# Order of the first pair's work in a fused cross-attention and expert kernel: x ahead of ctx, idle TensorE products before it, and two ctx loads on another queue

**Profiler page.** The page is one execution under the profiler, slowest core; times in us unless marked ns, Lnnn a source line. Parts: engine busy times, 40 slices in busy tenths (PEclk is TensorE's granted clock), DMA queues, the critical chain, the costliest instruction groups (busy, mean ns, idle before and its releaser), DMA issues.

```text
span 411.4 us, 11000 instructions
## 1 busy us (share of the span) xinstructions
PE 376.3 (91%) x3754; PEld 358.3 (87%) x3755; DVE 303.2 (74%) x688; ACT 259.7 (63%) x479; POOL 183.3 (45%) x166
## 2 busy tenths in 40 slices
PE   2899986899999998779999999999999999999895
PEld 1789975888988987459899999999999999999795
DVE  6699987889889888687937658393856739297684
ACT  4389977988888889988515345361535436150795
POOL 3256676877877777658350402205050310500244
PEclk9999997999999999779999999999999999999998
DMA  7547999567858571003068431405033230300022
GB/s 231 169 138 215 276 263 269 159 164 184 212 166 190 162 250 36 32 6 104 0 173 203 144 104 61 143 0 197 7 102 102 91 113 2 100 1 0 25 91 90
DMA packets 44082, 51.18 MB, mean 124 GB/s; under 512 B 3638, under 2 KB 37908, under 8 KB 44052
## 3 DMA queue, kind: packets, MB, share of 16 engines
q1 hardware_dynamic: 42420, 49.22, 41.0%
q10 hardware_dynamic: 1632, 1.57, 1.3%
HBM read 36.95 MB, written 8.45 MB: 110 GB/s over the span
## 4 chain that ended last, share of the span: by engine, by line
PE 67%; DVE 16%; ACT 7%; issue 6%; DMA 1%; POOL 1%; DVEq 1%; ACTq 0%; SPq 0%; POOLq 0%
PE ps L1352 17%; PE ps L1356 17%; PE ps L1354 17%; DVE mneg L1040 5%; PE ps L1422 3%; PE ps L1614 2%; PE ps L1691 2%; PE ps L1707 2%; PE ps L1460 1%; PE ps L1461 1%; ACT yrow_hi L947 1%; PE ps L1523 1%; ACT p L784 1%; DMA wraw<-in_L_xattn_Wk_dram 1%; DVE xn L1004 1%
## 5 line engine op out<-in xcount | busy, mean ns | idle before, releaser
L637 POOL TENSOR_TENSOR w_lo<-w1raw,w_hi 128x2048 fp32r<-128x2048 f32 x7 | 36.4, 5201 | 119.4 <-ACT w_hi L865 119.4
L612 POOL TENSOR_TENSOR p_lo<-p,p_hi 128x512 f16<-128x512 f32 x64 | 74.4, 1169 | 21.4 <-ACT p_hi L792 21.1
L922 ACT ACTIVATE h<-ps,const_t 128x528 f32<-128x528 f32 x64 | 44.8, 700 | 39.6 <-PE ps L1356 35.4
L1352 PE MATMUL ps<-xs_hi,w_hi 128*128 128x264 f32 x256 | 52.7, 284 | 1.2 <-ACT h L922 1.0
L1352 PE MATMUL ps<-h_hi,w_hi 128*128 128x264 f32 x256 | 52.8, 288 | 0.0
L1354 PE MATMUL ps<-xs_lo,w_hi 128*128 128x264 f32 x256 | 52.5, 284 | 0.0
L1356 PE MATMUL ps<-xs_hi,w_lo 128*128 128x264 f32 x256 | 52.5, 283 | 0.0
L870 ACT ACTIVATE w_hi<-w2raw 128x2048 fp32r<-128x2048 f32 x8 | 15.4, 1919 | 58.8 <-PE ps L1356 58.8
L1356 PE MATMUL ps<-h_hi,w_lo 128*128 128x264 f32 x256 | 52.1, 285 | 0.0
L1354 PE MATMUL ps<-h_lo,w_hi 128*128 128x264 f32 x256 | 52.1, 285 | 0.0
L1324 DVE TENSOR_SCALAR xsel<-ps,const_t 128x528 f32 (+1 forms) x16 | 12.3, 767 | 52.2 <-PE ps L1356 52.2
(11 more groups left out here) (201 smaller groups left out, 1034.9 us busy)
## 6 DMA issues: line engine op xcount, KB each, us to landing
w1raw<-in_L_ffn_w_dram SPq DMA_DIRECT2D x8, 1024.0 KB, 4.8
w2raw<-in_L_ffn_w_dram SPq DMA_DIRECT2D x8, 1024.0 KB, 5.3
vring<-vparts SPq DMA_DIRECT2D x8, 400.0 KB, 3.6
qk_scratch<-qparts SPq DMA_DIRECT2D x16, 192.0 KB, 2.7
qk_scratch<-kparts SPq DMA_DIRECT2D x16, 192.0 KB, 2.5
qst<-qk_scratch SPq DMA_DIRECT2D x16, 192.0 KB, 3.1
kst<-qk_scratch SPq DMA_DIRECT2D x16, 192.0 KB, 3.6
hot_t<-rank_rows SPq DMA_DIRECT2D x8, 264.0 KB
```

The lines of the kernel that those rows point to most:

```text
L612: pool.tensor_tensor(p_lo[r][:, heads, :], p32[:, g], p_hi[r][:, heads, :], ALU.subtract).then_inc(plo_ready, 1)
L637: pool.tensor_tensor(w1_lo[:], w1raw[:], f32(w1_hi[:]), ALU.subtract).then_inc(w1lo_ready, W1_PIECES)
L922: act.activation(h32[m % 2][:], ps[:, 2 * (m % 2):2 * (m % 2) + 2, 0:HALF], ACT.Gelu, bias=b1_col(e, m)).then_inc(gelu_done, 1)
L1352: pe.matmul(outs[j], hi, rhs_hi[j], start=first, stop=False)
```

**Timings so far.**

- time of the kernel, median of 3: 413.09 us (413.05 to 414.25)
- the profiled execution's own time: 413.13 us
- its span in the profile: 411.4 us
- PE busy (TensorE products): 376.3 us, 91%
- DVE busy (VectorE): 303.2 us, 74%
- ACT busy (ScalarE): 259.7 us, 63%
- POOL busy (GpSimd): 183.3 us, 45%
- chain that ended last: PE 67%, DVE 16%, ACT 7%, issue 6%

**Reference program.**

```python
Q = layernorm(x) @ Wq + bq;  K = ctx @ Wk + bk;  V = ctx @ Wv + bv      # 16 heads
attn = softmax(Q @ K.T / sqrt(16));  x = x + tanh(g_xattn) * ((attn @ V) @ Wo + bo)
n = layernorm(x)
scores = softmax(n @ router_w.T);  gate_vals, sel = top_k(scores_t, 33)
h = gelu(n[sel] @ w1 + b1);  y = (h @ w2 + b2) * gate_vals
out = x + tanh(g_ffn) * scatter_add(y at sel)
```

**Modification.** Five things change together. TensorE makes 20 idle products of 128 columns (to bank 5, which nothing reads) before its first transpose and 4 after the last. x is turned before ctx, and ScalarE copies the turned x before it cuts Wk, and the turned ctx before it cuts Wv; VectorE makes x's low part first, and ctx's after the biases are sorted. q's products wait for x's low part alone, k's for ctx's. The transposes of the biases come between q's and k's products. SyncE's load of x rows 4 to 15 is cut in two (4 to 7, 8 to 15), and SyncE, in place of ScalarE, loads ctx of the third pair between the two and ctx of the fourth ahead of the stores.

```diff
@@ -303,7 +303,7 @@
     dve_step, pool_step = sem("dve_step"), sem("pool_step")
 
     passed = sem("passed")
-    x_landed = [sem(f"x_landed{r}") for r in range(3)]
+    x_landed = [sem(f"x_landed{r}") for r in range(4)]
     c_landed = [sem(f"c_landed{r}") for r in range(2)]
     ln_stats, ln_std, xn_ready = sem("ln_stats"), sem("ln_std"), sem("xn_ready")
     tx_done, tc_done = sem("tx_done"), sem("tc_done")
@@ -429,7 +429,9 @@
         load_w(2, Wv)
         load_x(1, 2, 4)
         load_ctx(sp, 0, 1)
-        load_x(2, 4, NB)
+        load_x(2, 4, 8)
+        load_ctx(sp, 1, 0)
+        load_x(3, 8, NB)
         load_w(3, Wo)
         sp.dma_start(const_rows[0:NE * MH, :], b1.rearrange("e (m p) -> (e m) p", p=P)).then_inc(small_landed, 16)
         sp.dma_start(const_rows[NE * MH:NCONST, :], b2.rearrange("e (k p) -> (e k) p", p=P)).then_inc(small_landed, 16)
@@ -452,6 +454,7 @@
             sp.dma_start(vring[n][:].rearrange("p c h w -> p (c h w)"),
                          vparts[:, bass.ds(4 * i + 2 * n, 2)].rearrange("p c h w -> p (c h w)")).then_inc(ring_landed[n], 16)
 
+        load_ctx(sp, 1, 1)
         store(0, 0)
         store(0, 1)
         store(1, 0)
@@ -728,18 +731,18 @@
         act.activation(table_of[:, 0:1], eps[:], ACT.Sqrt)
         high_w(0)
         ln_root(0, 0)
+        high_in(0, 0, 0)
         high_w(1)
         high_in(0, 0, 1)
-        high_in(0, 0, 0)
+        high_w(2)
         ln_root(0, 1)
-        high_w(2)
         act.wait_ge(bias_ready, 1)
         act.wait_ge(consts_ready, 1)
 
         def stage_a(i):
             last = is_known(i) and i == NP // 2 - 1
             for r in range(2):
-                if not last:
+                if not last and not (is_known(i) and i == 0):
                     load_ctx(act, i + 1, r)
                 if not (last and r):
                     high_in(i + r, 1 - r, 1)
@@ -981,7 +984,7 @@
         def stats_in(i, r):
             p = 2 * i + r
 
-            dve.wait_ge(x_landed[min(p, 2) if is_known(p) else 2], 16)
+            dve.wait_ge(x_landed[(0, 1, 2, 2)[p] if is_known(p) and p < 4 else 3], 16)
             rows = rows_in(i, r)
             dve.bn_stats(stats[:, 0, :], rows[0])
             return step.mark(dve.bn_stats(stats[:, 1, :], rows[1]))
@@ -1048,11 +1051,11 @@
 
         dve.wait_ge(w_hi_ready, 1)
         dve.tensor_tensor(by_dim_out(w_lo[0][:]), by_dim(wraw[:, 0]), by_dim_out(f32(w_hi[0][:])), ALU.subtract).then_inc(wq_lo_ready, 1)
+        low_in(0, 0, 0)
         dve.wait_ge(bias_landed, 16 * 3)
         dve.tensor_copy(bias_rows[:, 1, :].rearrange("r (d h) -> r d h", d=DK),
                         bias_rows[:, 0, :].rearrange("r (h d) -> r d h", d=DK)).then_inc(bias_sorted, 1)
         low_in(0, 0, 1)
-        low_in(0, 0, 0)
         whole_norm(0, 1)
         dve.wait_ge(bias_tr, 1)
         dve.tensor_copy(bias_t[:, 0:2 * KD], ps[:, 7, 0:2 * KD])
@@ -1357,9 +1360,9 @@
             return ins
 
 
-        def turn_in(i, r):
+        def turn_in(i, r, which=slice(0, 2)):
             p = 2 * i + r
-            for bank, src, low, done in ((1, cin, clo_ready, tc_done), (0, xn, xlo_ready, tx_done)):
+            for bank, src, low, done in ((1, cin, clo_ready, tc_done), (0, xn, xlo_ready, tx_done))[which]:
                 if bank:
                     pe.wait_ge(c_landed[r], 16 * (i + 1))
                 else:
@@ -1373,10 +1376,9 @@
 
         def project(i, r):
             p = 2 * i + r
-            pe.wait_ge(xlo_ready, p + 1)
-            pe.wait_ge(clo_ready, p + 1)
             first = is_known(i) and p == 0
             for n, hi, lo, bank, free, done in ((0, xt_hi, xt_lo, 2, qrest_ready, q_done), (1, ct_hi, ct_lo, 3, krest_ready, k_done)):
+                pe.wait_ge((xlo_ready, clo_ready)[n], p + 1)
                 need(pe, free, p)
                 if first:
                     pe.wait_ge((wq_lo_ready, wk_lo_ready)[n], 1)
@@ -1385,6 +1387,8 @@
                         ins = product([ps[:, bank, m * PT:m * PT + PT]], w_hi[n][:, k, m * P:m * P + P],
                                       w_lo[n][:, k, m * P:m * P + P], [hi[r][:, k, :]], [lo[r][:, k, :]], k == 0, k == KD - 1)
                 ins.then_inc(done, 1)
+                if first and n == 0:
+                    turn_bias()
             need(pe, vrest_ready, p)
             if first:
                 pe.wait_ge(wv_lo_ready, 1)
@@ -1400,11 +1404,17 @@
                 pe.matmul(ps[:, bank, 0:columns], ident_b[:], head_row[:, 0:columns // P, :], start=True, stop=True)
 
         pe.wait_ge(ident_ready, 1)
-        turn_in(0, 0)
-
-        pe.wait_ge(bias_sorted, 1)
-        pe.transpose(ps[:, 7, 0:3 * KD], bias_rows[:, 1, :], ident[0:3 * KD, 0:3 * KD])
-        pe.transpose(ps[:, 7, 3 * KD:6 * KD], bias_rows[:, 0, :], ident[0:3 * KD, 0:3 * KD]).then_inc(bias_tr, 1)
+        pe.wait_ge(head_ready, 1)
+        idle_products(20, 5, P)
+        turn_in(0, 0, slice(1, 2))
+        turn_in(0, 0, slice(0, 1))
+        idle_products(4, 5, P)
+
+        def turn_bias():
+            pe.wait_ge(bias_sorted, 1)
+            pe.transpose(ps[:, 7, 0:3 * KD], bias_rows[:, 1, :], ident[0:3 * KD, 0:3 * KD])
+            pe.transpose(ps[:, 7, 3 * KD:6 * KD], bias_rows[:, 0, :], ident[0:3 * KD, 0:3 * KD]).then_inc(bias_tr, 1)
+
         def stacked(st, u, g, h):
 
             c = g // 2
```

**Effect.** Faster: a run takes 0.56% less time than it did.

The changed kernel takes 411.10 us (median of 20 runs, 408.24 to 414.77) against 413.29 us for the kernel before beside it (median of 20, 411.61 to 414.70): a ratio of 0.9944, 95% interval 0.9924 to 0.9964, so 0.56% faster. The ratios in this document are not quotients of the two medians, and they leave out as slow two of these 20 runs of the changed kernel (414.41 and 414.77 us) and, further down, one of the 12 with the loads as before (414.38 us). The spread grew from 3.1 to 6.5 us: the fastest runs of the changed kernel lie 3.4 us under the fastest of before, the slowest beside the slowest. The profiled execution took 408.69 us, with a span of 406.9 us, 4.5 us under before's 411.4. One profile is thus no measure of the median's 2.2 us, and where the rest of its 4.5 us comes from is a question of its own.

A forecast was written before the change was run, and what follows sets the result against it. The first pair of batches was taken to bound the kernel, through Wk's copy, x's low part and TensorE's lower level. Between 3.2 and 1.1 us won, it took 2.3, giving 410.8 us, range 409.4 to 412.8.

The forecast's parts named there:

- Time and sign: Whole kernel: 410.8 us forecast, 2.3 us won; faster 0.76, within 0.3% 0.17, slower 0.07.
- The early case: First pair: idle products bring TensorE's upper level by 9.3 us; second pair taken near 14.4, 3.2 us earlier.
- The late case: First pair: level rises only after about 5 us of q's products; v ends near 15.8, 1.1 us won.
- The mean of the two cases: Start of the kernel: 2.3 us taken, between 3.2 us (level up early) and 1.1 us (level up late).
- The gain travels: Past the first pair: VectorE and TensorE work without a transfer of note, so the 2.3 us should reach the end.
- Loads worth tenths at most: Loads of ctx off ScalarE's queue and earlier x rows: add at most tenths of a microsecond.
- The strongest objection: Clock dip at 65 to 71 us (0.65) doubled by early TensorE work: 3.5 us lost, near 414.4 us; slower 0.07.

**Why the prediction was right in sum, and where steps of it missed.**

The main cause of the measured 2.2 us is the idle products at the start: with 20 of them ahead of the first transposes and 4 behind, TensorE reaches its upper level (products of 256 columns 0.12 us apart, at the lower 0.21) ahead of or during the first pair's products instead of after most of them, and ScalarE takes the second pair of batches, that is, begins to copy its turned inputs, earlier. With those idle products alone taken away, order and loads kept, the kernel took 413.39 us, ratio 0.9994 (0.9972 to 1.0016) to the kernel before, and the second pair was taken at 17.70 us, against 17.60 before and 15.57 in the changed kernel's first profile. With the idle products alone in the old order the ratio was 0.9990 (0.9965 to 1.0016), so neither half of the change gave a measurable gain by itself.

- **Time and sign.** Forecast were 410.8 us and 2.3 us less than before; measured 411.1 and 2.2 less, and 1.4 less in a second comparison. Right.
- **The early case.** Forecast: with the level up by 9.3 us, q, k and v end near 13.8 and the second pair is taken near 14.4, limited by the low parts of Wk and Wv. In one execution with this first pair (that of the version with more idle products after stage A) the level was up by 7.8, and the pair was taken at 14.95. There Wk's low part was ready at 11.18 and k's products began at 11.32, so k's products did wait for it at the end, by some 0.1 us; Wv's was ready at 12.42, 0.4 us before v's began. In the changed kernel's first profile neither was the limit: Wk's was ready at 11.3 and k's products began at 11.9, Wv's at 12.5 and v's at 13.4. What was left out was TensorE's own work, the two transposes of the biases: k's first product began 0.43 us behind q's last, where the products are 0.12 apart.
- **The late case, where the forecast missed.** It said that with the level rising about 5 us into q's products, as before, the earlier start by itself would still win 1.1 us. Without the idle products q's products did start 0.7 us earlier, at 9.56, and the pair was taken at 17.70: nothing was won in that profile. The forecast put the transposes of the biases at nothing, though the change moves them from a wait of TensorE into its products; at the lower level they took back 0.6 us of the lead before v's products began. And the rise came at 15.7 us, against 15.6 in the kernel before, and not earlier with the start. With one profile each, that the rise does not follow the start is likely, not shown.
- **The mean of the two cases.** The forecast took 2.3 us between 3.2 and 1.1. In the five profiles that have both the idle products and the new order, the start won 2.65, 2.03, 1.37, 0.89 and 0.89 us (the last with 2.03 us of idle products added behind the first pair, taken off again), a mean of 1.6. The term was sized too high, and that the sum still met the median within 0.3 us is in part luck: the two comparisons of this change leave room for 1.5 to 3.1 us and for 0.0 to 2.3.
- **The gain travels.** Right. The eighth cut of v came 1.97 us earlier for 2.03 at the first. Holding the second pair back until 18.74 us, 1.14 later than before, gave a ratio of 1.0026 (1.0000 to 1.0052), 1.1 us.
- **Loads worth tenths at most.** Not contradicted: with the loads as before and all else changed, 412.53 us against 413.92, ratio 0.9930 (0.9896 to 0.9965). A wait of 1.33 us for x came up, and another wait behind it hid it.
- **The strongest objection, a doubled dip of the clock behind stage A.** The dip is real and did vary. Before, 6 us read 0.65 and the next 6 read 0.79. The changed kernel's two profiles had one stretch at 0.75 and one at 0.72, and none behind it. With the loads as before, though, three stretches read 0.72, 0.77 and 0.66: half more than before, and 0.8 us lost there, not the feared 3.5. From the last cut of v to the fourth row of maxima the kernel before took 19.7 us, the changed kernel 17.2 and 17.1 in its two profiles, the version with the old loads 20.5. That the changed kernel's executions won 2.5 us there was not foreseen. About 0.75 us of it is VectorE's subtraction into `bo_parts`, which took 0.42 us ahead of GpSimd's next subtractions instead of 1.26 in them. With idle products in TensorE's waits there no stretch was lowered, VectorE's work took as long as before, and this part took 17.9 us; the runs lay within 408.85 to 410.49 us.

What stays open: how much the part between the stages adds to the median. Both profiles of the changed kernel were of runs in the faster half of their series (408.69 and 409.74 us), so their 2.5 us there cannot stand for the median run. Whether an earlier start makes less lowered clock between the stages more likely, or whether the two are independent, no run separates. Two comparisons of the same change gave 0.9944 (0.9924 to 0.9964) and 0.9971 (0.9944 to 0.9999); the start's mean of 1.6 us, 0.4%, lies within both.

**What to carry to other kernels.**

Where a kernel's first real products wait for loads and run at TensorE's lower level, cheap products on tiles that are ready can bring the level up beforehand. In the one profile with a wait of 1.86 us between them and the real work the level was lost again, so look for the longest such wait and shorten it by the order of the other engines. Starting the real work earlier without them gained nothing here. Small work of TensorE that a wait used to hide costs time once it is moved between products: 0.6 us here for two small transposes at the lower level, about 0.4 at the upper. A single profile of such a kernel misleads by microseconds; mark where the changed region ends in several profiles, compare that with the median, and see whether the profiled runs lie in the faster or the slower half.

**What the runs showed of the hardware.**

- The time of the rise is not fixed by the program. Five profiles with the same idle products and the same order had it by 7.8, at 10.9, 11.9, 13.5 and 13.6 us. The Trainium skill, "TensorE: Matmul & The Clock Gate", Part 1, "What's actually happening", says that the activity monitor's window runs freely and is not restarted with the kernel, so that the point of change varies from run to run. The traces agree that it varies. The page puts the variation at 500 ns to either side; here it spans 5.8 us, and the measurement decides.
- A granted clock of 1.00 in the first microseconds is no proof of the upper level. The kernel before reads 1.00 for 10.2 to 13.0 us with products 0.21 us apart; with the idle products alone put into the old order, where the level had already risen and fallen, the same step of 0.21 us reads 0.50, which is 1.2 of 2.4 GHz. At the start, take the level from the step between products.
- In that same profile TensorE waited 1.86 us for x's low part, began q's products at 10.37 at the upper level and fell to the lower one at 10.8, where it stayed until 14.1, although the products stood next to each other.
- Float32 transposes of 128x128 follow the level as well: four took 1.06 to 1.12 us at the lower and 0.60 at the upper.
- A VectorE copy of 128x256 float32 took between 0.41 and 1.34 us in the eight profiles. It began 0.08 to 1.00 us behind the start of a GpSimd subtraction of 1.27 us and in all eight ended 0.14 to 0.16 us behind that subtraction's end. The Trainium skill, "GPSIMD Engine Reference", section "2. Architecture", says that GpSimd's SBUF read port is shared with VectorE. The rows agree with that; no run took the overlap away by itself.
